# A two-layer fused kernel: fewer expert weights loaded ahead, and another order of work at the hand-over and in the projections

### What is the reference?

```python
# layer 0
h = layernorm(x) * (1 + ca) + sa
x = x + ga * decayed_linear_attention(h)
h = layernorm(x) * (1 + cb) + sb
probs = softmax(h @ Wg); topv, topi = top_k(probs, 2)            # 8 experts
x = x + gb * sum_e we[e] * (relu(h @ W1[e] + b1[e]) @ W2[e] + b2[e])
# layer 1
h = layernorm(x) * (1 + ca1) + sa1
q, k, v = h @ wq.T, h @ wk.T, h @ wv.T                           # 16 heads
qf, kf = elu(q) + 1, elu(k) + 1
x = x + ga1 * ((qf @ (kf.T @ v)) / (qf * kf.sum()).sum() @ wo.T + bo)
h = layernorm(x) * (1 + cb1) + sb1                               # input of the last block
u = rms(h) * n1_w
q, k, v = heads_rms(u @ wq.T), heads_rms(u @ wk.T), u @ wv.T     # 16 heads of 16
h = h + causal_softmax(q @ k.T / 4) @ v @ wo.T                   # 64 columns left out
x = x + gb1 * (h + top2_of_4_experts(rms(h) * n2_w))             # 64 columns left out
```

### What does the change do?

Four orders change, and no arithmetic. The weights of two blocks, not five, are loaded ahead of the rows; those of the others follow each block's rows. GpSimd puts one pair of gathers of the second chunk, not two, ahead of the first chunk's norm, and VectorE takes each tile's statistics as the tile is summed. In a step of the projections GpSimd takes the root of the row norm within the step, ahead of the heads' sums. TensorE does the attention output's product (L1557) ahead of the second query-key product (`project(mid, 1, 1)`); VectorE adds its first half ahead of the key split (`low_keys`, L1973), and ScalarE reads the second query-key product later.

```diff
@@ -228,7 +228,7 @@
         ps_d = [bank[i][:].rearrange("p (t n) -> p t n", t=BT) for i in (2, 3)]
-        table_set = sem("table_set")
+        table_set, lk_tile_added = sem("table_set"), sem("lk_tile_added")
         ex_turned, ex_xT_ready, ex_up_done, ex_hid_act, ex_hid_dve, ex_down_done, ex_y_ready = (sem("ex_" + x) for x in
@@ -284,7 +284,7 @@
                 sp.wait_ge(table_set, 1)
-                for n in range(WR):
+                for n in range(2):
                     e = sp.value_load(s["table"][0:1, 0, n:n + 1], min_val=0, max_val=E0 - 1)
@@ -311,7 +311,7 @@
                         sp.dma_start(ex_xt[:, i], xs[at]).then_inc(ex_x_loaded[i], 16)
-                        if m >= 0:
+                        if n >= 2:
                             sp.dma_start(ex_w1[:, i], w1_d[e]).then_inc(ex_w1_loaded[i], 16)
@@ -376,9 +376,9 @@
                 gather(0)
-                gather(1, (0, 1))
+                gather(1, (0,))
                 keys_rstd_of(0)
-                gather(1, (2, 3))
+                gather(1, (1, 2, 3))
                 for step in range(lk_STEPS):
@@ -958,6 +958,9 @@
                                                                   ALU.mult, ALU.add)
+                            last.then_inc(lk_tile_added, 1)
+                            v.wait_ge(lk_tile_added, t + 1)
+                            last = nc.vector.bn_stats(lk_stats[:, t, :], X[:, 0, t, :])
                         last.then_inc(lk_x2_ready, 1)
@@ -969,11 +972,11 @@
                     v.wait_ge(lk_x2_ready, c + 1)
-                    for t in range(TILES):
-                        last = nc.vector.bn_stats(lk_stats[:, t, :], X[:, c, t, :])
-                    last.then_inc(lk_bn_done, 1)
-                    v.wait_ge(lk_bn_done, c + 1)
                     if c:
+                        for t in range(TILES):
+                            last = nc.vector.bn_stats(lk_stats[:, t, :], X[:, c, t, :])
+                        last.then_inc(lk_bn_done, 1)
+                        v.wait_ge(lk_bn_done, c)
                         v.wait_ge(lk_rstd_ready, c)
@@ -1447,11 +1450,6 @@
                     new, mid, old = step, step - 1, step - 2
-                    if live(mid):
-                        g.wait_ge(ssq_ready, mid + 1)
-                        nc.gpsimd.tensor_scalar(rms[:], ssq[:], 1.0 / D, RMS_EPS, ALU.mult, ALU.add).then_inc(rms_sum, 1)
-                        g.wait_ge(rms_sum, mid + 1)
-                        nc.gpsimd.tensor_tensor(rms[:], rms[:], halfneg[:], ALU.pow).then_inc(rms_ready, 1)
                     if live(new):
@@ -1475,6 +1473,11 @@
                         nc.gpsimd.tensor_tensor(rstd[:], rstd[:], halfneg[:], ALU.pow).then_inc(rstd_ready, 1)
+                    if live(new):
+                        g.wait_ge(ssq_ready, new + 1)
+                        nc.gpsimd.tensor_scalar(rms[:], ssq[:], 1.0 / D, RMS_EPS, ALU.mult, ALU.add).then_inc(rms_sum, 1)
+                        g.wait_ge(rms_sum, new + 1)
+                        nc.gpsimd.tensor_tensor(rms[:], rms[:], halfneg[:], ALU.pow).then_inc(rms_ready, 1)
                     if live(mid):
@@ -1545,7 +1548,6 @@
                         project(mid, 0, 0)
-                        project(mid, 1, 1)
                     if live(new):
@@ -1558,6 +1560,8 @@
                                 last.then_inc(out_done, 1)
+                    if live(mid):
+                        project(mid, 1, 1)
                     if live(old):
@@ -1569,10 +1573,10 @@
                     if live(mid):
-                        pe.wait_ge(raw_ready, 4 * mid + 2)
-                        pe.wait_ge(square_done, 4 * mid + 2)
-                        project(mid, 2, 0)
-                        project(mid, 3, 1)
+                        for t in (2, 3):
+                            pe.wait_ge(raw_ready, 4 * mid + t - 1)
+                            pe.wait_ge(square_done, 4 * mid + t - 1)
+                            project(mid, t, t - 2)
                         if live(new):
@@ -1829,8 +1833,6 @@
                         nc.scalar.activation(shiftT[:], ps[:, 7, 0:P], ACT.Copy).then_inc(st_read, 1)
-                    if live(mid):
-                        keep_raw(mid, 1)
                     if live(old):
@@ -1839,12 +1841,16 @@
                         nc.scalar.activation(qsq[:], qk[:, :, 0:D], ACT.Square).then_inc(qsq_ready, 1)
+                        if live(mid):
+                            keep_raw(mid, 1)
                         if old:
...
                     if live(mid):
+                        if not live(old):
+                            keep_raw(mid, 1)
                         keep_raw(mid, 2)
@@ -1923,6 +1929,10 @@
                     nc.vector.tensor_reduce(own[:].rearrange("p t h -> p (t h)"), by_head(prod[:]), AX, ALU.add).then_inc(own_ready, 1)
+
+                def low_keys(c):
+                    v.wait_ge(khi_ready, c + 1)
+                    nc.vector.tensor_tensor(lo(1).bitcast(F32R), of(1), hi(1), ALU.subtract).then_inc(klo_ready, 1)
 
@@ -1968,15 +1978,16 @@
                         nc.vector.scalar_tensor_tensor(shift[:, :, :, 1].bitcast(F32R), down[:], -1.0, shift[:, :, :, 0], ALU.mult, ALU.subtract).then_inc(shift_ready, 1)
-                    if live(old):
-                        v.wait_ge(khi_ready, old + 1)
-                        nc.vector.tensor_tensor(lo(1).bitcast(F32R), of(1), hi(1), ALU.subtract).then_inc(klo_ready, 1)
+                    if live(old) and not live(new):
+                        low_keys(old)
                     if live(new):
...
                                                     ALU.add).then_inc(x3_ready, 1)
+                            if p == 0 and live(old):
+                                low_keys(old)
                         v.wait_ge(x3_ready, new * 2 + 2)
```

### What does the profiler show before the change?

The page is one execution under the profiler, slowest core; times in us unless marked ns, Lnnn a source line. Parts: engine busy times, 40 slices in busy tenths (PEclk is TensorE's granted clock), DMA queues, the critical chain, the costliest instruction groups (busy, mean ns, idle before and its releaser), DMA issues.

```text
span 2587.2 us, 36298 instructions
## 1 busy us (share of the span) xinstructions
PE 2432.6 (94%) x13912; PEld 1474.6 (57%) x13912; DVE 920.6 (36%) x2014; ACT 1498.9 (58%) x2160; POOL 416.1 (16%) x442
## 2 busy tenths in 40 slices
PE   7997699997978879999999999999999999999999
PEld 5786588874556642222222222222236888888888
DVE  4777222226658862111210121021133333334332
ACT  2331122213446679999999999999994332332331
POOL 1245200007334421001000100010010000000000
PEclk9998799998989989999999999999999999999999
DMA  9922666643112353111411221011003000000000
GB/s 386 392 86 96 226 234 230 233 152 95 38 44 107 109 139 94 46 45 38 108 46 42 66 80 30 18 45 57 7 5 151 25 25 8 18 25 25 25 9 9
DMA packets 110848, 233.79 MB, mean 90 GB/s; under 512 B 17332, under 2 KB 55988, under 8 KB 107844
## 3 DMA queue, kind: packets, MB, share of 16 engines
q1 hardware_dynamic: 102228, 179.03, 21.5%
q10 hardware_dynamic: 2304, 35.65, 3.2%
q0 software_dynamic: 6144, 16.79, 2.0%
HBM read 133.89 MB, written 97.58 MB: 89 GB/s over the span
## 4 chain that ended last, share of the span: by engine, by line
PE 35%; ACT 25%; issue 7%; DVE 4%; POOL 2%; DVEq 0%; ACTq 0%; POOLq 0%
ACT pq_prob L1883 24%; PE pq_ps L1755 6%; PE pq_ps L1738 5%; PE pq_ps L1740 5%; PE pq_ps L1739 5%; PE pq_ps L1653 4%; PE pq_ps L1635 3%; PE pq_ps L1511 1%; POOL pq_prob L1487 1%; PE pq_ps L1557 1%; PE pq_ps L1713 1%; PE pq_ps L1764 1%; DVE pq_headsq L2011 0%; PE pq_ps L1580 0%; DVE pq_xh L1997 0%
## 5 line engine op out<-in xcount | busy, mean ns | idle before, releaser
L1883 ACT ACTIVATE pq_prob<-pq_ps 128x1024 f32<-128x1024 f32 (+3 forms) x1152 | 987.0, 1116 | 31.4 <-PE pq_ps L1635 25.5
L1653 PE MATMUL pq_ps<-pq_prob,s_vx 128*17 128x512 f32 (+3 forms) x4608 | 568.9, 566 | 11.6 <-POOL pq_prob L1487 9.5
L1635 PEld LDWEIGHTS pq_ps<-pq_qst,pq_kst 50*128 50x128 f32 x2304 | 207.8, 184 | 568.3 <-ACT pq_prob L1883 523.7
L1635 PE MATMUL pq_ps<-pq_qst,pq_kst 50*128 50x512 f32 (+3 forms) x2304 | 491.6, 466 | 17.0 <-ACT pq_prob L1883 13.2
L1487 POOL TENSOR_SCALAR_AFFINE_SELECT pq_prob<-pq_prob 128x512 f32<-128x512 f32 x128 | 86.6, 677 | 888.8 <-ACT pq_prob L1883 888.8
L2049 DVE RECIPROCAL pq_out_n<-pq_den 128x512 f32<-128x512 f32 x32 | 107.3, 3353 | 267.4 <-DMA pq_den<-den 267.3
L2043 DVE COPY pq_o_sb<-pq_ps 128x512 f32<-128x512 f32 x32 | 22.0, 687 | 506.5 <-PE pq_ps L1653 506.2
L1653 PEld LDWEIGHTS pq_ps<-pq_prob,s_vx 128*17 128x17 f32 x4608 | 76.5, 95 | 158.7 <-issue 127.2
L688 ACT ACTIVATE l_ex_hid<-l_ps,l_ex_w 128x256 f32<-128x256 f32 x78 | 32.8, 471 | 211.4 <-PE l_ps L561 211.4
L1915 ACT ACTIVATE f_ha<-pq_ps 128x512 f32<-128x512 f32 x96 | 57.4, 598 | 158.1 <-PE pq_ps L1740 157.9
L561 PE MATMUL l_ps<-l_ex_xT,l_ex_w 128*128 128x256 f32 x624 | 141.8, 380 | 0.3 <-ACT l_ex_xT L682 0.3
(11 more groups left out here) (327 smaller groups left out, 3611.6 us busy)
## 6 DMA issues: line engine op xcount, KB each, us to landing
xs<-l_zeros ACTq DMA_DIRECT2D x16, 2176.0 KB, 21.0
l_ex_w<-w2s SPq DMA_DIRECT2D x39, 640.0 KB, 5.7
l_ex_w<-in_w SPq DMA_DIRECT2D x39, 514.0 KB, 3.7
l_ex_xt<-xs SPq DMA_DIRECT2D x39, 256.0 KB, 2.7
xs<-l_ex_y SPq DMA_DIRECT2D x39, 256.0 KB, 2.2
kT<-pq_turned SPq DMA_DIRECT2D x8, 1024.0 KB, 4.2
qT<-pq_turned SPq DMA_DIRECT2D x8, 1024.0 KB, 4.2
pq_kst<-kT SPq DMA_DIRECT2D x64, 128.0 KB, 2.9
```

Source lines behind the costliest of these rows:

```text
L1635: last = nc.tensor.matmul(ps[:, 2 * pair_of[m] + a, q0:], kst[g % 2][64 * a:64 * a + 50, pair, kc * CH + j * P:kc * CH + (j + 1) * P], qst ...
L1653: last = nc.tensor.matmul(ps[32 * h:32 * h + VW, 6 + u % 2, q0:], vx[:, kc, j, (g * GH + h) * VW:(g * GH + h + 1) * VW], prob[:, n % RING, ...
L1883: nc.scalar.activation(prob[:, n % RING, 2 * pair:2 * pair + 2, q0:], ps[:, 2 * pair_of[m]:2 * pair_of[m] + 2, q0:], ACT.Exp).then_inc(exp ...
```

### How long did it take before?

| what | value |
|---|---|
| median of three runs | 2589.29 us (2588.92 to 2594.95) |
| the profiled execution's own time, its span | 2588.89 us, 2587.2 us |
| busy, share of the span: TensorE, ScalarE, VectorE, GpSimd | 94%, 58%, 36%, 16% |
| 265 to 287 us, between the scatters and the first expert block | TensorE busy 0.79 of 22 us, DMA share 0.95 |
| 287 to 575 us, expert blocks | TensorE busy 287.65 of 288 us |
| 575 to 705 us, gathers and sums of layer 1 | TensorE busy 107.55 of 130 us, GpSimd 72.93 us |
| 705 to 812 us, first steps of the projections | TensorE busy 79.27 of 107 us |
| 812 to 935 us, last steps of the projections | TensorE busy 105.40, VectorE 97.30 of 123 us |

### What happened to the run time?

The edit hardly moved the run time (+0.33%).

The kernel after takes 2597.78 us (14 runs, 2595.58 to 2602.09). The kernel before, run beside it, takes 2589.09 us (14 runs, 2585.94 to 2594.95). The ratio is 1.0033 (95% 1.0024 to 1.0041): slower by 8.7 us, where 10.5 us less had been predicted. The profiled execution took 2598.11 us, at a mean granted TensorE clock of 0.972, the same as in the profiled execution before.

A forecast was written before the change was run, and what follows sets the result against it. It took three stretches to be bound by chains of engines, not one engine's work. Rows 5.5 us off, hand-over 1 us added, projections 6 us off: 10.5 us off, so 2579 us, range 2571 to 2586 us.

The forecast's parts named there:

- the earlier root about 1 us twice: Projections: GpSimd's root of the row norm, taken earlier, should win about 1 us twice, named beside the first two steps.
- The counter-way named: Projections: later second query-key product delays transposes and VectorE's copies 1.5 us in six steps, 9 us back; slower 0.04.
- The output product's earlier start: Projections: output product starts at 867.9 instead of 869.8, second addition ends about 1.5 us earlier in half the later steps.
- The rows ahead of the experts: Ahead of the expert blocks: with two blocks' weights loaded first, first rows land near 281 instead of 286.6; 5.5 us off.
- The hand-over: Experts to layer 1's keys: statistics come about 1 us earlier, but GpSimd idles about 1.3 us; 1 us added.

### Why was the prediction wrong?

**What made the kernel slower** is the projections, 224.6 to 233.1 us, where 6 us less had been predicted. The cause is two orders of the change together: GpSimd's root of the row norm ahead of the heads' root, and VectorE's key split (the subtraction that makes the keys' second part) behind the first addition of the attention output. With the root put back and the split kept apart from GpSimd's product of queries and keys, `prod`, the kernel took 2583.33 us, 5.0 us under the kernel before run beside it instead of 8.7 over. So the two cost 13.7 us, and what is left of the change gains.

The first is the root. With this alone put back the kernel took 2590.08 us, 1.9 over the kernel before instead of 8.7, so alone it accounts for 6.8 us. The prediction had counted it as a gain, "the earlier root about 1 us twice", named beside the first two steps; with the root ahead these two take 23.35 and 26.21 us, with it put back 22.76 and 24.65. That step failed because it looked at the root and not at who waits for what stands behind it: ScalarE takes the heads' square root and two copies before it normalises the rows, and all of this stands behind the heads' root, which GpSimd now starts only after 1.2 us of row root. Before, those 1.2 us ran beside ScalarE's copies. TensorE's wait for the normalised rows grew from 2.56 to 2.75 us to 3.43 us in five steps in a row (2.14 with the root put back), and the steps grew from 25.0 and 26.2 us to 27.4 us. The same move alone, in the kernel before, took 2595.68 us against 2588.31 us; its one profiled run shows hardly any longer steps, so where those 7.4 us lie in its other runs stays open.

The second is the key split. The prediction did not price its move at all and so took its length as fixed; it measured 3.38 us instead of 1.65 us, since it now starts 0.07 us behind `prod` (821.10 against 821.03) and ends 1.09 us behind that one's end. With `prod` made to wait, the split took 1.22 us. The Trainium skill (SBUF — State Buffer, section "Who interferes with whom") says that a VectorE instruction with two inputs in SBUF contends with a GpSimd instruction that reads SBUF, and that the order of issue decides which of them blocks. The trace agrees in both orders: before, with the split first, the split took 1.40 to 1.81 us and `prod` 3.24; after, with `prod` first, `prod` took 2.37 us and the split 3.38. Kept apart, with the root left ahead, the kernel took 2594.50 us, 2.3 us better, which is not clear of noise. Its trace tells why so little: in a step whose row transposes ran at full clock it took 26.47 us instead of 27.40, and in four others, at half the clock, 1.0 us came back. With the root put back as well it was 6.9 us better than with the root put back alone.

**The counter-way named** in the prediction, that the second query-key product comes too late, was not it. With this product alone put back ahead of the output product the kernel took 2606.42 us, 18.3 over before instead of 8.7. That its 2594 us come nearer to the measured time than the forecast is chance.

**The output product's earlier start**, from which most of the gain in the projections was forecast, did come: this product started 5.45 us behind the row transposes, where it had started 6.34 and 7.78 us behind them in turn. With both costs out, the projections take 218.6 us instead of 224.6, the 6 us that were forecast. The match is partly luck: in that kernel the root, which had been put at about 2 us of gain, is back in its old place, and the split is shorter than it was before (1.22 us against 1.65); and of the 6.0 us, 3.2 lie in the first two steps and 1.9 in the five behind them.

**The rows ahead of the experts**, with two blocks' weights loaded ahead of them instead of five, were right: 5.5 us were forecast, the stage fell from 22.09 to 17.19 us, 4.9 us, and it was 16.8 to 17.3 us in the five other kernels that kept this part. How it came was not quite as told: the loads went out 1.8 us sooner after the table, where 3.7 had been expected, and their data came 3.1 us sooner after that. About 1 us came back in the expert blocks: 289.55 us became 290.6, and they took 290.4 to 290.7 us in all six kernels with the later weights.

**The hand-over** from the experts to layer 1's keys, with one pair of gathers ahead of the first chunk's norm instead of two, had the right sign and a third of the size: 1 us was forecast for GpSimd's idle time, which is there (1.28 us). The stage grew by 3.0 us, and with the hand-over put back alone it was 133.2 us again and the kernel 2593.91 us, 5.8 over before. The stage was 135.9 to 136.2 us in all five kernels with the new order and 133.0 to 133.2 in the three with the old one. What was left out is TensorE: served 1 us earlier with the first chunk, it waits 4.25 us for the second instead of 1.12 us, and does the next transposes and products in 1.62 and 3.12 us instead of 1.09 and 1.95.

The whole, from the rows, the expert blocks, the hand-over and the projections: -4.9 + 1.0 + 3.0 + 8.5 = 7.6 us in the profiled executions, out of 8.7 by the medians, against -5.5, nothing, +1 and -6 forecast.

### What carries over to other kernels?

Before an instruction is moved ahead in an in-order engine, list what stands behind it and who waits for that: a short piece off the chain (1.2 us of root, hidden beside another engine's copies) becomes part of the chain when it is put in front of the piece that others wait for. When a VectorE operation with two inputs in memory is moved, look at what GpSimd does in the new place, as its duration isn't its own: 1.22 us alone, 3.38 behind a GpSimd product. Where two chains are of nearly one length, undoing one shows little (0.6 and 0.9 us of a step alone, 2.3 together); undo both together before calling either harmless. And compare steps at one clock before a median is read as the price of an order: with the split kept apart, a step took 26.5 us at full clock and 27.4 at half.

### What did the runs show of the hardware?

- VectorE's split (128x1024 float32, both inputs in SBUF) and GpSimd's product (128x1024) do not share their time: whichever started second ended about one undisturbed duration, or a little less, behind the end of the first (1.09 us behind `prod` for the split, which takes 1.22 us alone; 2.22 to 2.25 us behind the split for `prod`, which takes 2.37 us alone).
- TensorE comes out of a wait of 3.4 us at full clock (2.4 GHz) in one step and at half (1.2 GHz) in another. In the kernel after, the eight transposes behind a wait of 3.43 us took 1.06 us; in the run with the split kept apart, those behind 3.44 us took 1.94 us, and the granted clock over the 16 us around them was 0.79 instead of 1.00. Behind 2.14 us, with the root put back, they took 1.07 us. A long wait isn't needed either: with the root put back and the split kept apart, the eight behind a wait of 1.87 us took 1.06 us and the next eight, 0.22 us later, 1.97. The Trainium skill (TensorE: Matmul & The Clock Gate, section "What's actually happening") says that the low clock is the default and that activity lifts it. The trace agrees in that the slow rows stand behind waits; which of the waits would be followed by them no row here told ahead.
- One kernel's time can spread by 12 us along with its clock: 2589.89 us at a mean granted clock of 0.972 to 2601.93 at 0.966 with the root moved alone in the kernel before. The kernel before beside it spread over 6.3 us (2584.80 to 2591.08), and the kernel after, with the same waits of 3.43 us, over 6.5 (2595.58 to 2602.09).
